# A two-layer graph network on one core: the running sums of the attention weights made on GpSimd instead of VectorE

## The edit

The additions keep their operands, their order and their semaphore; GpSimd executes them, in a loop of its own after its constants. VectorE's helper and its call are gone.

```diff
+        def weights_summed(pool, at, j, s, par):
+
+            pool.wait_ge(m_p, at(j, NT, s + 1))
+            if s == 1:
+                pool.wait_ge(m_sumlow, at(j, 1, -1))
+                before = tb[:, 0, :]
+            else:
+                pool.wait_ge(m_sum, at(j, NT - 1, s - 1))
+                before = psums[:, par, :]
+            pool.tensor_tensor(psums[:, par, :], before, tb[:, s % 2, :], ALU.add).then_inc(m_sum, 1)
+
...
             pool.memset(ones16[:], 1.0).then_inc(s_const, 1)
+            for u in range(2 * H - 1):
+                for s in range(1, NT):
+                    weights_summed(pool, counter(pool, u), 1, s, (u + 1) % 2)
...
-        def weights_summed(dve, at, j, s, par):
-
-            if s == 0:
-                return
-            dve.wait_ge(m_p, at(j, NT, s + 1))
-            if s == 1:
-                dve.wait_ge(m_sumlow, at(j, 1, -1))
-                before = tb[:, 0, :]
-            else:
-                dve.wait_ge(m_sum, at(j, NT - 1, s - 1))
-                before = psums[:, par, :]
-            dve.tensor_tensor(psums[:, par, :], before, tb[:, s % 2, :], ALU.add).then_inc(m_sum, 1)
-
...
                         weights(dve, at, j + 1, s, tv)
-                        weights_summed(dve, at, j + 1, s, par)
```

## The program it belongs to

```python
h = (x @ W).reshape(n, H, C)                     # H = 8 heads, C = 768
alpha_s = jnp.einsum('nhc,hc->nh', h, a_s)
alpha_d = jnp.einsum('nhc,hc->nh', h, a_d)
e = jax.nn.leaky_relu(alpha_s[src] + alpha_d[dst], NEG_SLOPE)
m = jax.ops.segment_max(e, dst, num_segments=n)
e = jnp.exp(e - m[dst])
denom = jax.ops.segment_sum(e, dst, num_segments=n)
alpha = e / (denom[dst] + EPS)
msg = h[src] * alpha[:, :, None]
out = jax.ops.segment_sum(msg, dst, num_segments=n)
```

## Baseline

| | |
|---|---|
| median of 3 runs | 1754.31 us (1753.67 to 1754.48) |
| profiled execution | 1757.55 us, span in the trace 1755.5 us |
| TensorE (PE) busy | 1715.8 us, 98% |
| VectorE (DVE) busy | 1397.4 us, 80% |
| ScalarE (ACT) busy | 876.1 us, 50% |
| GpSimd (POOL) busy | 2.4 us, 12 instructions |
| mean granted TensorE clock | 0.997 of full speed |
| first and last addition begin | 311.9 and 1456.4 us |

### Profiler output for the unedited kernel

One profiled execution on the slowest core, in us unless ns is written; L12 is line 12 of the kernel. 1 busy time (PEld: TensorE's weight loads), 2 busy tenths in 40 slices (PEclk: granted clock), 3 DMA queues, 4 the chain that ended last, 5 costly groups with the idle time before them and its releaser, 6 DMA issues.

```text
span 1755.5 us, 25140 instructions
## 1 busy us (share of the span) xinstructions
PE 1715.8 (98%) x8766; PEld 903.9 (51%) x8766; DVE 1397.4 (80%) x2457; ACT 876.1 (50%) x1288; POOL 2.4 (0%) x12
## 2 busy tenths in 40 slices
PE   8999999889999999999999999999999999999999
PEld 3444444444454444545454544545454544579659
DVE  8989769878888888888878888888888877678821
ACT  5989665726353444535353544445354453457220
POOL 0000000000000000000000000000000000000000
PEclk9999999999999999999999999999999999999999
DMA  7544751332232514232233414233241314400001
GB/s 264 151 145 128 272 203 57 118 93 73 84 100 75 140 23 134 55 104 72 85 101 110 138 27 131 54 103 72 84 130 44 102 46 132 147 8 32 19 27 64
DMA packets 135625, 173.27 MB, mean 99 GB/s; under 512 B 21912, under 2 KB 98248, under 8 KB 133200
## 3 DMA queue, kind: packets, MB, share of 16 engines
q1 hardware_dynamic: 133376, 165.43, 31.5%
q10 hardware_dynamic: 2128, 6.29, 0.9%
HBM read 164.78 MB, written 6.91 MB: 98 GB/s over the span
## 4 chain that ended last, share of the span: by engine, by line
PE 79%; DVE 9%; ACT 5%; DMA 4%; issue 2%; SPq 0%; DVEq 0%; ACTq 0%
PE ps L1974 25%; PE ps L2007 17%; PE ps L1994 17%; PE ps L1863 9%; PE ps L2151 4%; PE ps L2159 3%; DMA w_raw<-in_L_gnn_W_dram 2%; PE ps L1919 2%; DMA xt<-in_x_dram 1%; DMA mask_half<-mask_dram 1%; DVE w_low L932 1%; ACT h_high L1603 1%; PE ps L2095 1%; PE ps L1843 1%; DVE h_low L953 1%
## 5 line engine op out<-in xcount | busy, mean ns | idle before, releaser
L1974 PE MATMUL ps<-p_high,xh 128*128 128x512 f16 x720 | 273.8, 380 | 1.8 <-DVE work L924 1.8
L1974 PE MATMUL ps<-p_low,xh 128*128 128x512 f16 x720 | 273.5, 380 | 0.0
L1974 PE MATMUL ps<-p_high,xl 128*128 128x512 f16 x720 | 273.4, 380 | 0.0
L1863 PE MATMUL ps<-dst_hot,src_hot 128*128 128x512 f16 x1024 | 224.0, 381 | 9.9 <-DVE dst_hot L760 9.0
L1994 PE MATMUL ps<-z_high,w_high 128*128 128x512 f16 x576 | 218.3, 379 | 6.0 <-DVE w_low L932 4.5
L1994 PE MATMUL ps<-z_high,w_low 128*128 128x512 f16 x576 | 218.3, 379 | 0.0
L1994 PE MATMUL ps<-z_low,w_high 128*128 128x512 f16 x576 | 218.3, 379 | 0.0
L1573 ACT ACTIVATE z_high<-work 128x512 f16<-128x512 f32 x96 | 60.5, 630 | 232.9 <-DVE work L924 232.9
L1863 PEld LDWEIGHTS ps<-dst_hot,src_hot 128*128 128x128 f16 x1024 | 99.9, 98 | 133.6 <-DVE src_hot L758 10.8
L1560 ACT ACTIVATE p_high<-tb 128x512 f16<-128x512 f32 x126 | 79.4, 630 | 146.7 <-DVE tb L888 146.7
L2007 PE MATMUL ps<-w_high,h_high 128*128 128x512 f16 x760 | 139.0, 326 | 3.6 <-DVE w_low L937 3.5
(11 more groups left out here) (266 smaller groups left out, 2890.1 us busy)
## 6 DMA issues: line engine op xcount, KB each, us to landing
w_raw<-in_L_gnn_W_dram SPq DMA_DIRECT2D x192, 384.0 KB, 3.9
wv<-in_L_gnn_W_dram SPq DMA_DIRECT2D x48, 384.0 KB, 3.9
mask_half<-mask_dram SPq DMA_DIRECT2D x14, 1024.0 KB, 8.9
work<-in_L_gnn_W_dram SPq DMA_DIRECT2D x12, 768.0 KB, 6.8
wv<-in_L_gnn_W_dram SPq DMA_DIRECT2D x12, 768.0 KB, 6.2
as_row<-logit_rows SPq DMA_DIRECT2D x16, 512.0 KB, 6.7
ab_rows<-ab_dram SPq DMA_DIRECT2D x15, 512.0 KB, 4.7
arow<-in_L_gnn_a_src_dram SPq DMA_DIRECT2D x8, 384.0 KB, 5.2
```

Source lines behind the costliest of these rows:

```text
L1863: mm = pe.matmul(ps[:, b, :], src_hot[:, c % RING, b * P:(b + 1) * P], dst_hot[:, c % RING, :], start=(j == 0), stop=(j == CG - 1))
L1974: mm = pe.matmul(bank[(k + 1) % 2], a[:, s, kk], b[j][:, s, :], start=(s == 0 and n == 0), stop=(s == NT - 1 and n == 2))
```

## Measured

The edit hardly moved the run time (+0.19%).

The kernel became slower: 1757.34 us against 1754.30 us (medians of 20 runs each), 3.0 us or 0.17% more, where 2.3 us less were forecast. The ratio of the runs is estimated at 1.0019, with a 95% interval of 1.0013 to 1.0025.

The account below looks back on a forecast made before the run. TensorE was taken to set the time in the half-head loop. Seven first-half-head additions less, 4.9 us, minus about 1 us for the later last sum, were counted as 2.5 us won, nothing elsewhere: 1752.0 us, range 1747.5 to 1757.5.

Parts of the forecast that it names:

- the 0.2% either way: Whole kernel: time within 0.2% of before, chance 0.52, against 0.30 for faster and 0.18 for slower.
- TensorE sets the time of the loop: Loop over half-heads, 480 to 900 us: TensorE busy 417.93 of 420 us, VectorE 348.94; shorter VectorE work returns nothing.
- the chain of waits: Loop over half-heads, 480 to 900 us: it was said to run through matmuls alone.
- what could move lay mainly in the first half-head: TensorE idle time ended by VectorE, 4.5, 3.5 and 3.1 us, mostly in the first half-head; 2.5 us counted as won.
- The duration of an undisturbed addition on GpSimd: Each moved addition, two inputs and 512 columns: estimated at 0.9 to 1.6 us on GpSimd against 0.693 us on VectorE.
- seven additions less, 4.9 us, minus about 1 us for the later last sum: First half-head: this VectorE saving should remove most of the 3.1 us low-sum wait and a little of the weight splits.
- less if GpSimd's reads hold up VectorE's: First half-head: the gain shrinks if GpSimd's reads delay VectorE's; no size given.
- TensorE's wait for the low part of the sum: TensorE's 3.1 us wait on the low sum; most of it should be removed.
- The forecast's way to the other side: GpSimd additions block VectorE's SBUF operands, about 1.2 us lost per 0.69 saved; some 5 us added, 1759 us; slower 0.18.
- a slot of the ring is overwritten two steps later: Schedule steps last about 5 us and a slot is overwritten two steps later, so GpSimd additions of 0.9 to 1.6 us fit.
- TensorE reaches its denominator some 4 us after VectorE has finished the low part: Usual half-head: some 4 us lie between low part and denominator, while the last sum gets later by under 1 us.

## Review

### Why the prediction was wrong

The kernel took 1757.34 us where 1752.0 us was forecast. That lies inside the range by 0.16 us, and inside the 0.2% either way that had got the largest chance, but this is luck: the forecast pointed to 2.3 us faster and the kernel became 3.0 us slower.

**The main cause.** While the first half-head is multiplied, VectorE is nearly without a gap and TensorE waits for it. There GpSimd's additions hold VectorE's instructions up and finish the last sum later. From the start of that half-head to the next denominator the kernel took 92.80 us instead of 90.94, 1.86 us more, and with only the seven additions made there on GpSimd 92.76 us; with these seven back on VectorE and the other 98 on GpSimd it was 90.92 us. Seven extra additions on GpSimd whose results nothing in that half-head waits for, with all of VectorE's kept, made the same stretch 94.76 us: the hold-up by itself is enough. With the last of the seven alone put back on VectorE it was 92.14 us, so about 0.66 us are the slower last sum. Of the other 1.2 us, 0.28 are a wait of ScalarE for the first addition, and some 0.9 are the hold-ups, less what VectorE saved.

**The second cause.** The later additions cost nothing inside the halves of the targets; the stretch between two usual denominators stayed at 78.27 us. But where the halves meet, TensorE waits for the last h tile, and there ScalarE first waits for the half-head's last sum: 1.42 us of idle time ahead of it in place of 0.18 us. TensorE's wait that follows was 0.8 us in each of the three kernels with these additions on GpSimd, 0.28 us in the kernel before, and absent in the three others that have the last sum on VectorE. The stretch from the seventh to the eighth denominator was 83.1 us in the first three, 82.60 in the kernel before and 82.2 in the last three: 0.5 us of the change by the trace of the kernel before, 0.9 by the others. The two causes make 2.4 to 2.8 of the 3.0 us. This split is read from the traces: the times of the single kernels differ from the kernel before by little more than their intervals, and the second cause does not show in them beyond the noise.

**What was right.** That TensorE sets the time of the loop and shorter work on VectorE returns nothing there: from 480 to 900 us it is busy for 418.36 of 420 us after the change. (In the kernel before, the chain of waits there runs through matmuls for some 94%, not through them alone.) That what could move lay mainly in the first half-head. The duration of an undisturbed addition on GpSimd, estimated at 0.9 to 1.6 us, measured 1.27.

**The step that failed.** The forecast took "seven additions less, 4.9 us, minus about 1 us for the later last sum" as won on VectorE in the first half-head, and left the hold-ups as "less if GpSimd's reads hold up VectorE's", without a number. They turned the gain into a loss: TensorE's wait for the low part of the sum, of which most was to go, grew from 3.1 to 4.8 us. The maximum that took 1.22 us took 2.30 behind a GpSimd addition, and two 0.42 us instructions took 0.89 and 0.88. Nor was the full 4.9 us there to be had: in the early steps VectorE waits for ScalarE after TensorE, and the idle time ahead of that instruction grew from 0.93 to 1.66 us in each of two steps. The forecast's way to the other side, each addition blocking VectorE for its whole duration, 1759 us, named the mechanism that came; but only four of the seven additions held an instruction of VectorE up, by 0.46 to 1.08 us.

**Two smaller steps.** The forecast had it that a slot of the ring is overwritten two steps later, so that GpSimd's longer additions fit. Once they did not: ScalarE waited 0.17 us for the first of them, and the half-head ran 0.28 us later from there. And "TensorE reaches its denominator some 4 us after VectorE has finished the low part" looked at the denominator alone; in the kernel before it is 1.8 to 4.3 us in the usual half-heads, mostly near 2, which was enough there. The same sum stands ahead of the h tile in ScalarE's order, and that path has no slack where the halves meet.

The Trainium skill, page "SBUF — State Buffer", section "Who interferes with whom", says that a VectorE instruction with two SBUF inputs contends with a GpSimd instruction that reads SBUF, that the ports they share are an exclusive lock, and that issue order decides who blocks. The trace agrees as to the length: the maximum begun at 349.71 us ended some 1.1 us late, behind an addition that ended at 350.94. As to the order it agrees in that case only; in two like it the maximum went ahead of an addition that had been issued before it. By this rule, as an estimate, the freed 0.69 us is set against a hold-up of up to 1.27 us each time the two engines meet; the longest measured in the changed kernel is 1.08 us.

### What to carry to other kernels

Work moved from VectorE to GpSimd is not free for VectorE: look at what VectorE executes in the microseconds after the moved work can start, and put up to one GpSimd duration (here 1.27 us) against each saved 0.69 us, in the stages where VectorE is the limit. Where VectorE has slack, as in the usual half-head here, neither the saving nor the hold-up shows. For a moved result, list every engine that waits for it, also the one that overwrites what the moved work reads, and look at what stands behind the waiting instruction in its queue, most of all where a hidden stage ends.

### What the runs showed of the hardware

- A GpSimd addition of two 128x512 f32 tiles in SBUF takes 1.27 us undisturbed against VectorE's 0.69 us, 1.83 times as long; the page "GPSIMD Engine Reference" of the Trainium skill, section "3.1 Elementwise — side-by-side cycle accounting", gives 1.96 for four times the columns.
- Of the 105 additions 57 took 1.26 to 1.28 us, 46 took 1.97 to 1.99 and two 3.11 and 3.12. The longest is what was left of two VectorE instructions, a weight split and a maximum, plus one undisturbed addition.
- The hold-up reaches one-input instructions as well: the 128x512 f32 minimum with a constant took 0.88 to 0.98 us in all 31 cases in which it ran beside a GpSimd addition, and 0.41 to 0.43 us in the other 65.
- Who goes first is not settled by these rows. Three times in the first half-head GpSimd's addition was issued 0.17 us after a weight split with a maximum right behind it; twice VectorE's maximum went ahead and GpSimd waited (3.12 and 3.11 us), once GpSimd did (1.99 us) and the maximum took 2.30 us. What decides it stays open.
